# Row maxima turned at tile 20, rows copied in fewer pieces, bf16 edge flags, and a part of the leaky ReLU on VectorE

### What is the reference?

```python
# layer 0
scores = (x @ W @ a1)[:, None] + (ent @ W @ a2)[None, :]
e = where(scores > 0, scores, 0.2 * scores)
e = where(adj > 0, e, -9e15)
h = softmax(e, axis=1) @ ent + x
x = layernorm(x + elu(h))
# layer 1
a = (adj == 1)
x1 = a @ x / sum(a, axis=1, keepdims=True)
x = layernorm(x + concatenate([x1, x], axis=1) @ weight + bias)
```

### What was edited?

Six things change. The minima of the next unit are turned at tile 20 of the current one (before: 10 tiles ahead of its end), the shifts at tile 23, and the rows are taken at tile 23 (in block 0: 6, 4 and 3 tiles ahead of the end). The copies of the rows are issued behind the first pair of the next unit (before: the fourth), in pieces of up to 9 pairs (before: 4). The flags are bf16 in SBUF and become fp8 in the DMA that stores them; they have 4 slots (before: 6). VectorE makes `relu(s + t)` for every sixth tile from block 1 on, in its program behind the sweep 22 pairs ahead. The units of block 0 are cut at 6, 13, 22. In block 0 VectorE sweeps the next unit's first pair ahead of three units' statistics, and some epilogue steps move by one pair or six tiles.

```diff
-ESLOTS = 6
-SPREAD = 4
+ESLOTS = 4
+SPREAD = 9
-LEAD = 21
+LEAD = 22
-UNITS = [(0, k0, k1) for k0, k1 in ((0, 5), (5, 12), (12, 21), (21, BP))]
+UNITS = [(0, k0, k1) for k0, k1 in ((0, 6), (6, 13), (13, 22), (22, BP))]
+TURN_BEST, TURN_PARTS, TAKE_ROWS = (6, 20), (4, 23), (3, 23)
+def ahead(u):
+    return 1 <= u <= 3
 def by_vector(g):
-    return False
+    return g >= PAIR * BP and g % VEC_EVERY == VEC_EVERY - 1
-        edge = sb("edge", [P, ESLOTS, PW], FP8)
+        edge = sb("edge", [P, ESLOTS, PW], BF16)
-                pool.dma_start(edges[q], edge[:, q % ESLOTS, :].bitcast(I16)).then_inc(edge_st[q % ESLOTS], 16)
+                pool.dma_start(edges[q].bitcast(FP8), edge[:, q % ESLOTS, :]).then_inc(edge_st[q % ESLOTS], 16)
-                if b >= 2 and k == 4:
+                if b >= 2 and k == 5:
                     power(b - 2)
                 for u in range(U - 1):
-                    if q == first_pair(u + 1) + 3:
+                    if q == first_pair(u + 1) - (u == 0):
                         place_rows(u)
-                V.tensor_scalar(edge[:, q % ESLOTS, :], a, 1.0, None, ALU.is_equal,
-                                saturate=False).then_inc(edge_in, 1)
+                V.tensor_scalar(edge[:, q % ESLOTS, :], a, 1.0, None, ALU.is_equal).then_inc(edge_in, 1)
                     sweep(q0 + k)
                     relus_behind(q0 + k)
+                    if k == 0 and ahead(u - 1):
+                        stats(u - 1)
                     if u >= 3 and closes(u - 3):
-                        if k == 3:
+                        if k == 4:
                             add_elu(b - 2)
-                        if k == 5:
+                        if k == 6:
                             split_x1(b - 2)
-                stats(u)
+                close_best(u)
+                if not ahead(u):
+                    stats(u)
-                    if u + 1 < U and t == n - (1 if early else 6):
+                    if u + 1 < U and t == (n - TAKE_ROWS[0] if early else TAKE_ROWS[1]):
                         take_rows(u + 1)
-                    if t == 19 and opens(u) and b:
+                    if t == 25 and opens(u) and b:
                         exp_elu(b - 1)
-                    if u + 1 < U and t == n - (3 if early else 10):
+                    if u + 1 < U and t == (n - TURN_BEST[0] if early else TURN_BEST[1]):
                         turn_best(u + 1)
-                    if u + 1 < U and t == n - (1 if early else 7):
+                    if u + 1 < U and t == (n - TURN_PARTS[0] if early else TURN_PARTS[1]):
                         turn_parts(u + 1)
```

More of the change, by code:

```diff
@@ L499, in _, with close_best @@
             STATS = 8
+            def close_best(u):
+                b = UNITS[u][0]
+                dve.wait_ge(best_up, first_pair(u) + pairs_of(u))
+                V.tensor_tensor(best16[0:J, :], best[0:J, 0:IB], best[0:J, IB:PW], ALU.min).then_inc(best_in, 1)
+                if closes(u) and b + 1 < BLOCKS:
+                    dve.wait_ge(best_in, u + 1)
+                    clear_best(b + 1)
             def stats(u):
@@ L507, in step @@
                     link(ins, stat_step, u * STATS)
[L509 to L513, removed]
                 if u == 0:
```

### What did one profiled run look like?

The page is one execution under the profiler, slowest core; times in us unless marked ns, Lnnn a source line. Parts: engine busy times, 40 slices in busy tenths (PEclk is TensorE's granted clock), DMA queues, the critical chain, the costliest instruction groups (busy, mean ns, idle before and its releaser), DMA issues.

```text
span 1803.0 us, 29796 instructions
## 1 busy us (share of the span) xinstructions
PE 1465.1 (81%) x12132; PEld 562.3 (31%) x12272; DVE 1093.1 (61%) x1621; ACT 1186.6 (66%) x1153; POOL 420.1 (23%) x629
## 2 busy tenths in 40 slices
PE   5454674978797979797979797979788999989896
PEld 2111111212121212121212121212122226989896
DVE  7558685667677767866696678757876303222233
ACT  0454774877797969797979797979788994000000
POOL 2223233122313222323141324222331100000000
PEclk8677887998999989898989898989899999999998
DMA  8768595768787977788697959786975452978680
GB/s 202 176 125 184 120 235 98 163 126 203 132 169 133 231 130 158 134 204 157 129 173 184 174 120 195 171 167 124 208 143 124 122 132 39 382 256 279 226 283 19
DMA packets 124305, 303.29 MB, mean 168 GB/s; under 512 B 32561, under 2 KB 32625, under 8 KB 124041
## 3 DMA queue, kind: packets, MB, share of 16 engines
q0 software_dynamic: 64592, 210.93, 57.9%
q1 hardware_dynamic: 57273, 86.24, 15.1%
q10 hardware_dynamic: 2304, 4.20, 0.6%
HBM read 360.89 MB, written 75.56 MB: 242 GB/s over the span
## 4 chain that ended last, share of the span: by engine, by line
PE 33%; issue 28%; DVE 13%; DMA 11%; ACT 10%; POOL 4%; SPq 0%; POOLq 0%; DVEq 0%; ACTq 0%
PE ps L886 16%; DMA off<-rowst 10%; PE ps L889 9%; ACT prob L716 8%; PE ps L876 8%; DVE best L484 4%; POOL off L376 3%; DVE off L474 2%; DVE edge L478 2%; DVE top L522 1%; ACT ps L707 1%; POOL adjb L358 1%; PE ps L847 1%; POOL edges L381 1%; DMA ent<-ent_t 0%
## 5 line engine op out<-in xcount | busy, mean ns | idle before, releaser
L716 ACT ACTIVATE prob<-ps,t_lo 125x1024 f32<-125x1024 f32 x528 | 579.6, 1098 | 256.1 <-PE ps L876 256.1
L707 ACT ACTIVATE ps<-s_bc,t_hi 125x1024 f32<-125x1024 f32 x528 | 590.2, 1118 | 15.8
L886 PE MATMUL ps<-prob,ent 125*64 125x512 f32 x2112 | 589.9, 638 | 7.5 <-ACT denT L725 7.5
L876 PE MATMUL ps<-off,negrow 128*128 128x512 bf16 x916 | 299.6, 398 | 278.9 <-DMA off<-rowst 251.0
L381 POOL DMA_DIRECT2D edges<-edge x264 | 148.7, 563 | 965.8 <-DVE edge L478 947.0
L889 PE MATMUL ps<-prob,ones 125*32 125x256 f32 x4224 | 344.3, 398 | 0.0
L474 DVE TENSOR_SCALAR off<-adjb,code 125x1024 bf16<-125x1024 bf16 x528 | 235.7, 489 | 178.0 <-PE ps L876 177.7
L478 DVE TENSOR_SCALAR edge<-adjb 128x2048 fp8e4<-128x2048 bf16 x264 | 322.2, 1221 | 0.0
L484 DVE TENSOR_TENSOR best<-best,off 125x2048 bf16<-125x2048 bf16 x264 | 321.8, 1219 | 0.0
L938 PE MATMUL ps<-adjb,off 125*128 125x129 f16 x4224 | 247.4, 222 | 10.4 <-issue 5.5
L938 PEld LDWEIGHTS ps<-adjb,off 125*128 125x128 fp8e4 x4224 | 246.0, 99 | 10.8 <-issue 10.7
(11 more groups left out here) (117 smaller groups left out, 447.4 us busy)
## 6 DMA issues: line engine op xcount, KB each, us to landing
adjb<-adj_t POOLq DMA_DIRECT2D x264, 512.0 KB, 8.3
edges<-edge POOLq DMA_DIRECT2D x264, 256.0 KB, 5.6
off<-edges SPq DMA_DIRECT2D x88, 768.0 KB, 5.4
s_bc<-s_row SPq DMA_DIRECT2D x8, 512.0 KB, 8.3
off<-rowst POOLq DMA_DIRECT2D x56, 48.0 KB, 9.8
ent<-ent_t SPq DMA_DIRECT2D x1, 2112.0 KB, 8.9
x_d<-x SPq DMA_DIRECT2D x8, 260.0 KB, 15.8
xs<-x_t SPq DMA_DIRECT2D x8, 256.0 KB, 16.0
```

The costliest lines, as they stand in the source:

```text
L707: A.activation(score[g % 2][0:J], s_bc[0:J, b % 2, :], ACT.Relu, bias=t_hi[0:J, jt:jt + 1]).then_inc(relu_in, 1)
L716: A.activation(prob[0:J, g % PROBS, :], score[g % 2][0:J], ACT.Exp, bias=t_lo[0:J, jt:jt + 1]).then_inc(prob_in, 1)
L876: ins = M(score[g % 2][:, h * HALF:(h + 1) * HALF], negrow[:, :], off[:, at + h * HALF:at + (h + 1) * HALF], start=False, stop=True, skip_ ...
L886: M(ps[h * F:(h + 1) * F, 4, :], ent[0:J, jt, :], pr[:, h * HALF:(h + 1) * HALF], start=fresh, stop=True, skip_group_check=True)
```

### How long did it take before?

| what | before |
| --- | --- |
| median of 3 runs | 1805.97 us |
| profiled execution, its own time | 1804.86 us |
| its span in the trace | 1803.0 us |
| TensorE matmul busy | 1465.1 us (81%) |
| ScalarE busy | 1186.6 us (66%) |
| VectorE busy | 1093.1 us (61%) |
| GpSimd busy | 420.1 us (23%) |

### What did the forecast say?

The prediction took ScalarE's and TensorE's pace inside units, alternating with TensorE's stalls for copied rows between units, as the bound. Gains of 190 us less 115 us given back made 75 us less: 1730 us, range 1655 to 1800.

### What happened to the run time?

The edit saved 9.3% of the run time.

The kernel after takes 1636.78 us (median of 3 runs, 1636.61 to 1637.79) against 1805.97 us: ratio 0.9066, 95% interval 0.9045 to 0.9086. That is 169 us less. Nearly all of it lies in layer 0: the last addition of offsets begins at 1335.1 us of the span, before at 1502.7 us. More than a third of it is there already when block 1 begins.

A forecast was written before the change was run, and what follows sets the result against it.

The forecast's parts named there:

- The 115 us charged for the narrowing store and the leaky parts on VectorE: Loss in the forecast's sum: 16 us a block on both, put at 115 us together.
- The 25 us credited to block 0: Gain forecast in block 0, about 25 us, from the earlier order and bf16 flags.
- What bounds the kernel: Inside a unit ScalarE and TensorE set the pace, some 2.15 us a tile; between units TensorE idles for copied rows, 251.0 us.
- What the earlier rows give: At unit boundaries, earlier turns, taking and copies were to remove nearly all of 14 waits, 140 us, plus 25 us behind them.
- The chain from the turned minima to the copies: At unit boundaries: turns 4 to 9 us sooner, rows and copies 6 us or more, fewer issues 1 us; exceeds 10.94 us.
- slow tiles: Tiles behind the waits in blocks 1 to 7, some 25 us expected to go with them.
- the 14 waits of blocks 1 to 7: TensorE's waits of about 10 us each for copied rows; nearly all were to go, 140 us.
- What gives back: Costs set against the 190 us gain: flags narrowed in the DMA and VectorE's leaky parts, 16 us a block, 115 us together.
- The narrowing store: In the DMA, a pair takes 3.3 us, or 4.5 us if flags cost by what is read, against 4.3 us for two tiles.
- The flags' time: On VectorE, bf16 flags should take some 0.7 us instead of 1221 ns.
- The leaky parts on VectorE: 77 parts, estimated at 1.2 us each, tie TensorE to VectorE with two pairs' room; bursts of 4 to 8 us become waits.
- The slower end that was named: Each of 77 parts late by one sweep, about 2.7 us: 208 us lost against 190 won, about 1825 us; slower 0.11.

### Why was the prediction wrong?

**The outcome and its cause.** 1730 us with a range of 1655 to 1800 was forecast, and 1636.78 us was measured. The main cause of the gain is that the row offsets reach the ring before the unit that needs them begins. With every leaky part on ScalarE, old turns and old copies take 1813.2 us and the new ones 1596.7 us, and TensorE's waits for the copied rows fall from 259.5 to 36.7 us.

**The steps that failed.** Two terms of the sum were mis-sized. The 115 us charged for the narrowing store and the leaky parts on VectorE measured 49 us. The 25 us credited to block 0 fell short: with the 10 us that the forecast gave to the wait at block 1's start, this allowed 35 us up to there, and the rows' timing alone gave 65 us. The forecast's total of 115 was also not quite its own 16 us for each of seven blocks, which is 112.

**What bounds the kernel: right.** ScalarE's and TensorE's pace inside a unit and a stall of about 10 us between units were named. Once the stalls were gone and VectorE had no leaky parts, ScalarE was busy 789 of 800 us in the middle of layer 0.

**What the earlier rows give: right in blocks 1 to 7, too small in block 0.** The chain from the turned minima to the copies was said to shorten by more than the 10.94 us stall, by the turns and by the copies' place both. About 190 us were credited in all: 140 us of waits, 25 us of slow tiles behind them and 25 us in block 0. The rows' timing measured 216 us. Neither half would have done: the turns alone gave 105 us, the copies alone 134 us. Between the traces with old and with new timing, every leaky part on ScalarE in both, the stretch from block 1's first to the last addition shortened from 1191.2 to 1037.9 us, by 153 us, where 155 us were credited (13 of the 14 waits and the slow tiles). The slow tiles were real: TensorE's busy time for the same program fell by 23 us, from 1464.8 to 1442.0 us, with the mean granted clock up from 0.907 to 0.964. Block 1's first addition came 65 us earlier, at 256.57 us and not at 321.14 us. The forecast took the 14 waits of blocks 1 to 7 for about 10 us each and gave block 0 only 25 us, but the first five waits, at the starts of block 0's units and of block 1, took 20.2 to 26.2 us each in the kernel before, 114.5 of the 251.0 us. In the kernel after they take 34.9 us. The cheaper flags had no share in this: without the rows' timing, the flags, the new cuts, block 0's new order and the moved epilogue steps came to 10 us slower.

**What gives back: 49 us, not 115.** The prediction charged 16 us a block for the narrowing store of the flags and for tying TensorE to VectorE's leaky parts. With both left out the kernel took 1588.2 us, 49 us less than the kernel after. Put in one after the other, the bf16 flags cost 8 us and then the leaky parts 40 us by the medians (39 by the ratios). The order matters: with the leaky parts in first, they cost 69 us and the bf16 flags win 20. With 49 us given back the forecast would have been 190 less 49, 141 us less, or 1665 us, inside its own range and still 28 us too high, about what block 0 was short by.

**The narrowing store: it did load the queue, but cost little time.** The prediction reckoned 3.3 us of all transfer engines for a pair without the narrowing and up to 4.5 us with it, against 4.3 us for two tiles, and took this as a loss. The software queue's share of the span was, in the run with all leaky parts on ScalarE, bf16 flags first and then fp8 flags (queue, packets, MB, share of 16 engines):

```profile
q0 software_dynamic: 80912, 210.93, 73.1%
```

```profile
q0 software_dynamic: 64016, 210.93, 62.6%
```

73.1% of 1593.5 us over 264 pairs is 4.4 us a pair, and 62.6% of 1587.8 us is 3.8 us. So the narrowing adds about 0.65 us a pair, not up to 1.2 us, and that the 4.5 us came out so near is in part luck, as the plain pair had been put 0.5 us too low. Over all pairs it is 171 us of queue time, and the transfers' share of the middle stretch rises from 0.87 to 1.02. Yet the time moved by 8 us, and in the traces none of it after block 1's start. There 4.4 us a pair about equals two tiles at 2.18 us, and the ring of 24 pairs stands between the sweeps and TensorE; that these two are the reason is argued, not tested.

**The flags' time: right.** About 0.7 us was forecast, 684 ns measured. The Trainium skill, VectorE: DVE Perf Modes, section What auto-detection actually checks, says that an operation with a single source takes its fastest mode when every tensor is 16-bit with step 1 or -1 and source and destination are in SBUF with even or equal outer dimensions; the section Side-by-side: where the cycles go for N=2048 bf16 has about 693 ns for this mode, four elements a cycle, and 1224 ns for two elements a cycle. This case's rows agree, 684 ns in bf16 and 1221 ns with the fp8 output. What VectorE saved, 141.5 us, was worth 20 us of time where VectorE had the leaky parts too, and minus 8 us where it had not.

**The leaky parts on VectorE: right in sign.** They were said to tie TensorE to VectorE with little room. Taken away, the kernel is 39 us faster, 1596.7 us. They shorten ScalarE's work by 77 x 1118 ns, 86 us, but in a stretch without waits of the kernel after TensorE's additions begin 2.12 us apart (712.82 and 714.94), where ScalarE alone gave 2.18 us (770.88 and 773.06 in the run without the parts). So about 0.06 us a tile, 28 us over 462 tiles, is an estimate of all that they could give. Against this stand 24.3 us of waits for these parts, 14.5 us more for the minima at tile 20 and 9.4 us more for the rows' part of the scores (`s_col`), which VectorE makes for a later block; all are waits for VectorE, which spends 209.5 us of its program standing ahead of a part. TensorE's busy time also rose by 8 us. These come to 56 us, 28 us net; the rest of the 39 us is not accounted for. With fp8 flags, where a sweep is longer, the parts cost 69 us (1657.2 against 1588.2). The slower end that was named, each part late by a sweep, did not come: 26 of the 77 made TensorE wait, 0.9 us each.

### What carries over to other kernels?

Where an engine stalls at a boundary for a small chain of dependent steps, look for how early each link could run and how early its issue stands in the issuing engine's program; here the two moves were worth 105 and 134 us singly and 216 us together. List the stalls one by one before taking their mean: the first five of 18 held 114.5 of 251.0 us. Work that is moved to an idle engine with a program in order is not free: 1.3 us of a leaky part on VectorE pinned it to TensorE's pace, and of what ScalarE saved TensorE's own pace left an estimated 0.06 us a tile. And a fuller queue need not cost its own time: 171 us more of transfers moved this kernel by 8 us. Judge it by the waits of the engine that sets the pace, not by its share.

### What did the runs show of the hardware?

Storing bf16 as fp8 through GpSimd's software queue made 64 more packets of each 256 KB store (16,896 over 264 stores) and took about 0.65 us more of all transfer engines, for the same bytes written. Between the two runs with every leaky part on ScalarE, fp8 flags with 6 slots and bf16 flags with 4, the median time from issue to landing of the flags went from 7.8 to 13.8 us and of the adjacency loads, in the same queue, from 10.3 to 15.7 us. The rows' small copies pass through it too: the median time to landing of 48 KB was 9.8 us in the kernel before, and 14.7 us with the bf16 flags beside the old timing of the rows. The Trainium skill, DMA: Bandwidth & Descriptors, section Two DMAs through the same engine are not ordered, says that within one queue of one engine descriptors start in order; small copies behind loads of 512 KB that take longer to land when the queue is fuller are in keeping with it, though no run here isolates the order.

A leaky part of 1024 f32 elements into PSUM took 1283 ns on VectorE and 1118 ns on ScalarE.
